# One prologue stage folded into its neighbours, and a query split that takes two blocks at a time

## What was changed

`stage_weights` is gone.

- Its constants, the loads of `wcat` and of the biases, `query_all`, PE's bias product and DVE's bias additions are now in `stage_project`, ahead of its loop. SP's order there is: rows of blocks 0 and 1, three loads of `wcat`, three biases, the destinations, zeros, two `rows_done`, then `wmix` and `rel_in`. PE waits for the three loads of `wcat` alone. DVE normalises block 0, makes `query_all`, normalises block 1, finishes `lane64` and `bound`, casts the destinations and adds the biases.
- The mean of `wmix` and the split of the relation table are now in `stage_tiles`, on DVE between line 545 and the wait for the gathered edges.
- POOL's split runs once in a turn, on two blocks: 4 operations on 512 columns in place of 8 on 256. `qr` has two blocks; `qf_used` rises once in a turn, after the second of the four operations, and DVE waits for `qf_used >= i + 1` with `i` the turn.

```diff
-def stage_weights(nc, A, M, R):
...
-            pe.wait_ge(loaded, 16 * n_loads)
-            pe.wait_ge(v_step, 5)
...
             for u in range(2):
                 sp.dma_start(x[:, u, :], x_d[u]).then_inc(x_in[u], 16)
+            for j, name in enumerate(("L0_gnn_Wq", "L0_gnn_Wk", "L0_gnn_Wv")):
+                sp.dma_start(wcat[:, :, j * C:(j + 1) * C], rows(A[name], KC)).then_inc(S["wcat_in"], 16)
+            for j, name in enumerate(("L0_gnn_bq", "L0_gnn_bk", "L0_gnn_bv")):
+                sp.dma_start(bias_in[:, j * C:(j + 1) * C],
+                             A[name].rearrange("(a n) -> a n", a=1).broadcast_to([P, C])).then_inc(S["bias_loaded"], 16)
             sp.dma_start(dst_i[:], A["dst"].rearrange("(p k) -> p k", p=EROWS)).then_inc(S["dst_in"], 16)
...
             for u in range(2):
                 rows_done(u, u)
+            sp.dma_start(M["wmix"][:], rows(A["mix_WkvT"], KC)).then_inc(M["mix_in"], 16)
+            for half in range(2):
+                sp.dma_start(M["rel_in"][half * 64:half * 64 + 64, :], A["L0_gnn_rel_w"]).then_inc(M["mix_in"], 16)
...
             dve.wait_ge(S["dst_in"], 16)
             nc.vector.tensor_copy(dst[:], dst_i[:]).then_inc(S["dst_cast"], 1)
+            dve.wait_ge(S["bias_loaded"], 48)
+            dve.wait_ge(S["bias_done"], 2)
+            fixed.mark(nc.vector.tensor_tensor(bias[:, 0:512], bias_in[:, 0:512], bias_ps[:, 0, :], ALU.add))
+            fixed.mark(nc.vector.tensor_tensor(bias[:, 512:768], bias_in[:, 512:768], bias_ps[:, 1, 0:256], ALU.add))
+            fixed.settle()
+            fixed.mark(nc.vector.tensor_scalar(bias[:, 0:C], bias[:, 0:C], D ** -0.5, None, ALU.mult))
...
-                    dve.wait_ge(S["qf_used"], g + 1)
+                    dve.wait_ge(S["qf_used"], i + 1)
...
+                st = Steps(pool, S["p_step"], i * PER)
+                part = lambda j: q3[:, bass.ds(i * 2, 2), j, :]
+                pool.wait_ge(S["qf_ready"], i * 2 + 2)
+                pool.nop(nofuse=True)
+                st.mark(nc.gpsimd.tensor_copy(part(0), qf[:]))
+                st.settle()
+                pool.nop(nofuse=True)
+                nc.gpsimd.tensor_tensor(qr[:], qf[:], part(0), ALU.subtract).then_inc(S["qf_used"], 1)
+                pool.wait_ge(S["qf_used"], i + 2)
+                pool.nop(nofuse=True)
+                st.mark(nc.gpsimd.tensor_copy(part(1), qr[:]))
+                st.settle()
+                pool.nop(nofuse=True)
+                st.mark(nc.gpsimd.tensor_tensor(part(2), qr[:], part(1), ALU.subtract))
+                st.settle()
...
+            pe.wait_ge(S["wcat_in"], 48)
+            pe.wait_ge(S["query_wide"], 2)
+            for b, (lo, n) in enumerate(((0, 512), (512, 256))):
+                for k in range(KC):
+                    last = nc.tensor.matmul(bias_ps[:, b, 0:n], query_all[:, k, :], wcat[:, k, lo:lo + n],
+                                            start=(k == 0), stop=(k == KC - 1))
+                last.then_inc(S["bias_done"], 1)
...
+            dve.wait_ge(M["mix_in"], 48)
+            heads = M["wmix"][:].rearrange("p k (h d) -> p k h d", d=MD)
+            st.mark(nc.vector.tensor_scalar(rel_s[:], M["rel_in"][:], 0.2, None, ALU.mult))
+            then(nc.vector.tensor_reduce(mean[:], heads, AX_X, ALU.add))
...
             dve.wait_ge(S["gathered"], 16 * TS_COLS)
```

More of the change, by code:

```diff
@@ L190, in stage_project @@
         sem = lambda name: ctx.enter_context(nc.semaphore(name))
+        query = sb("query", [P, KC])
+        query_all = sb("query_all", [P, KC, P])
+        bias_in = sb("bias_in", [P, 3 * C])
+        bias_ps = ctx.enter_context(nc.psum_tensor("bias_ps", [P, 2, 512], F32))
         x = sb("px", [P, 2, C])
@@ L288, in _ @@
             first = Steps(dve, S["v_step"])
-            for w in range(2):
-                dve.wait_ge(x_in[w], 16)
-                normalise(first, w, w)
+            dve.wait_ge(x_in[0], 16)
+            normalise(first, 0, 0)
+            dve.wait_ge(S["ones_set"], 2)
+            dve.wait_ge(S["query_set"], 16)
+            for k in range(KC):
+                nc.vector.tensor_scalar(query_all[:, k, :], M["ones"][:], query[:, k:k + 1], 0.1,
+                                        ALU.mult, ALU.mult).then_inc(S["query_wide"], 1)
+            dve.wait_ge(x_in[1], 16)
+            normalise(first, 1, 1)
+            dve.wait_ge(S["ident_set"], 5)
+            fixed.mark(nc.vector.tensor_scalar(M["lane64"][:], M["lane"][:], 64.0, -64.0, ALU.is_ge, ALU.mult))
+            fixed.mark(nc.vector.tensor_scalar(M["bound"][:], M["bound"][:], -0.5, None, ALU.add))
+            fixed.settle()
+            fixed.mark(nc.vector.tensor_tensor(M["lane64"][:], M["lane64"][:], M["lane"][:], ALU.add))
             dve.wait_ge(S["dst_in"], 16)
             nc.vector.tensor_copy(dst[:], dst_i[:]).then_inc(S["dst_cast"], 1)
+            dve.wait_ge(S["bias_loaded"], 48)
+            dve.wait_ge(S["bias_done"], 2)
+            fixed.mark(nc.vector.tensor_tensor(bias[:, 0:512], bias_in[:, 0:512], bias_ps[:, 0, :], ALU.add))
+            fixed.mark(nc.vector.tensor_tensor(bias[:, 512:768], bias_in[:, 512:768], bias_ps[:, 1, 0:256], ALU.add))
+            fixed.settle()
+            fixed.mark(nc.vector.tensor_scalar(bias[:, 0:C], bias[:, 0:C], D ** -0.5, None, ALU.mult))
+            fixed.settle()
             PER = 1
@@ L317, in _ @@
         def _(pool):
-            nc.gpsimd.memset(qr[:], 0.0).then_inc(S["qf_used"], 2)
-            pool.wait_ge(S["qf_used"], 2)
+            nc.gpsimd.memset(M["ident"][:], 0.0).then_inc(S["ident_set"], 1)
+            nc.gpsimd.memset(M["ones"][:], 1.0).then_inc(S["ones_set"], 1)
+            nc.gpsimd.memset(M["eps"][:], EPS).then_inc(S["ones_set"], 1)
+            pool.wait_ge(S["ident_set"], 1)
+            nc.gpsimd.affine_select(out=M["ident"][:], in_=M["ident"][:], compare_op=ALU.not_equal, fill=1.0,
+                                    base=0, pattern=[[-1, P]], channel_multiplier=1).then_inc(S["ident_set"], 1)
@@ L358, in count @@
                                      accum_out=M["count"][:, bass.ds(n, 1)]).then_inc(S["counted"], 1)
+            act.dma_start(query[:], A["L0_gnn_query_emb"].rearrange("(k p) -> p k", k=KC),
+                          allow_slow_non_contiguous=True).then_inc(S["query_set"], 16)
+            act.wait_ge(S["ones_set"], 2)
             deviation(0)
@@ L364, in _ @@
             act.wait_ge(S["dst_cast"], 1)
+            act.wait_ge(S["w_step"], 2)
             with act.Fori(0, TURNS) as i:
@@ L415, in stage_tiles @@
         sem = lambda name: ctx.enter_context(nc.semaphore(name))
+        mean = sb("wmean", [P, KC, 2 * MH])
+        rel_s = sb("rel_s", [P, D])
+        rel_1 = sb("rel_p1", [P, D], BF16)
+        rel_2 = sb("rel_p2", [P, D], BF16)
+        rel_3 = sb("rel_p3", [P, D], BF16)
+        rel_r1 = sb("rel_r1", [P, D])
+        rel_r2 = sb("rel_r2", [P, D])
         first_edge = sb("t_first_edge", [P, RBLK + 1])
@@ L545, in _ @@
             nc.vector.memset(M["src"][:, TS_ROWS:, :], 0.0).then_inc(S["cleared"], 1)
+            dve.wait_ge(M["mix_in"], 48)
+            heads = M["wmix"][:].rearrange("p k (h d) -> p k h d", d=MD)
+            st.mark(nc.vector.tensor_scalar(rel_s[:], M["rel_in"][:], 0.2, None, ALU.mult))
+            then(nc.vector.tensor_reduce(mean[:], heads, AX_X, ALU.add))
+            st.mark(nc.vector.tensor_copy(rel_1[:], rel_s[:]))
+            then(nc.vector.tensor_scalar(mean[:], mean[:], 1.0 / MD, None, ALU.mult))
+            st.mark(nc.vector.tensor_tensor(rel_r1[:], rel_s[:], rel_1[:], ALU.subtract))
+            for k in range(KC):
+                st.mark(nc.vector.tensor_tensor(heads[:, k], heads[:, k],
+                                                mean[:, k, :, None].broadcast_to([P, 2 * MH, MD]), ALU.subtract))
+            st.settle()
+            then(nc.vector.tensor_copy(rel_2[:], rel_r1[:]))
+            then(nc.vector.tensor_tensor(rel_r2[:], rel_r1[:], rel_2[:], ALU.subtract))
+            then(nc.vector.tensor_copy(rel_3[:], rel_r2[:]))
+            for j, part in enumerate((rel_1, rel_2, rel_3)):
+                st.mark(nc.vector.tensor_copy(M["rel3"][:, j, :], part[:]))
+            st.settle()
             dve.wait_ge(S["gathered"], 16 * TS_COLS)
```

42 lines of the change are left out of this document (20 added, 22 removed).

## The computation

```python
xn = _layernorm(x, axis=-1)
# inside the edge attention, with node_features = xn
enh = node_features + 0.1 * query_emb[None, :]
Q = (enh @ Wq + bq).reshape(N, H, D)
K = (enh @ Wk + bk).reshape(N, H, D)
V = (enh @ Wv + bv).reshape(N, H, D)
mod_k = K[src] + 0.2 * rel_w[edge_relations][:, None, :]
scores = jnp.einsum('ehd,ehd->eh', Q[dst], mod_k) / D ** 0.5
# inside the token mixing: keys and values lose their mean over the last axis
k, v = _inst_norm_lastdim(k), _inst_norm_lastdim(v)
```

## Baseline

| | |
|---|---|
| median of 3 runs | 2462.45 us (2461.45 to 2463.22) |
| the profiled execution, its own time | 2461.19 us |
| its span on the core | 2459.4 us |
| busy, share of the span | PE 80%, DVE 73%, POOL 60%, ACT 35% |
| first work of `stage_project`, of `stage_tiles` | 19.52 us, 188.19 us |
| first gather of `stage_scores` | 217.09 us |

### Its profile

One profiled execution on the slowest core, in us unless ns is written; L12 is line 12 of the kernel. 1 busy time (PEld: TensorE's weight loads), 2 busy tenths in 40 slices (PEclk: granted clock), 3 DMA queues, 4 the chain that ended last, 5 costly groups with the idle time before them and its releaser, 6 DMA issues. The chain is left out here.

```text
span 2459.4 us, 50773 instructions
## 1 busy us (share of the span) xinstructions
PE 1975.9 (80%) x11356; PEld 1409.3 (57%) x11357; DVE 1793.0 (73%) x3100; ACT 868.6 (35%) x2796; POOL 1476.1 (60%) x1460
## 2 busy tenths in 40 slices
PE   6993777776776777776756999999889999779996
PEld 3542544544444454454535877777655555468885
DVE  6765999999999999999967778888776665231111
ACT  3551111111111111111106777777535555432221
POOL 3665777777777777777741777777664441024342
PEclk9996888888888888888878999999999999889998
DMA  5666999999999999999996988888534552464451
GB/s 169 211 205 182 362 363 357 360 359 355 357 356 359 359 362 359 357 357 362 357 229 199 316 281 278 280 278 280 193 129 154 200 188 106 158 242 179 151 182 39
DMA packets 388110, 649.78 MB, mean 264 GB/s; under 512 B 40234, under 2 KB 235950, under 8 KB 387924
## 3 DMA queue, kind: packets, MB, share of 16 engines
q1 hardware_dynamic: 200132, 277.43, 34.6%
q0 software_dynamic: 77824, 262.55, 29.9%
q10 hardware_dynamic: 110096, 109.07, 12.6%
HBM read 471.00 MB, written 178.83 MB: 264 GB/s over the span
## 5 line engine op out<-in xcount | busy, mean ns | idle before, releaser
L758 POOL DMA_INDIRECT s_kv<-kv_d,s_index x832 | 792.6, 953 | 266.0 <-issue 237.6
L1399 PE MATMUL a_sum_ps<-a_w,a_is_dst 128*128 128x260 f32 x1760 | 402.9, 387 | 20.5 <-DVE sums L1370 11.8
L1312 POOL TENSOR_TENSOR a_w<-a_v,a_w 128x512 f32<-128x512 f32 x220 | 299.1, 1365 | 164.0 <-ACT a_w L1269 106.8
L1399 PEld LDWEIGHTS a_sum_ps<-a_w,a_is_dst 128*128 128x128 f32 x1760 | 328.2, 191 | 95.1 <-issue 24.7
L904 PE MATMUL s_q_ps<-q,s_is_dst 128*128 x2496 | 369.2, 305 | 10.4 <-DVE s_key L813 9.3
L857 PE MATMUL s_mv_ps<-s_mixed 128*128 128x128 f32 x416 | 104.3, 429 | 270.4 <-DVE s_mixed L793 270.4
L808 DVE TENSOR_TENSOR s_key<-s_kv,s_rel_ps 128x1024 f32<-128x1024 f32 x208 | 253.4, 1218 | 65.7 <-issue 43.8
L904 PEld LDWEIGHTS s_q_ps<-q,s_is_dst 128*128 128x128 bf16 x2496 | 254.1, 108 | 80.4 <-issue 12.6
L1285 ACT ACTIVATE a_w<-a_v,a_w 128x64 f32<-128x64 f32 x1100 | 285.8, 335 | 3.3 <-DMA a_v<-v_d 3.3
L1346 DVE SCALAR_TENSOR_TENSOR a_is_dst<-node_of,first_node,a_col_ps 128x256 f32<-128x256 f32 x440 | 209.2, 476 | 82.7 <-PE a_sum_ps L1399 65.0
L818 DVE TENSOR_REDUCE s_part<-s_key 128x16 f32<-128x1024 f32 x208 | 253.7, 1220 | 10.7
(11 more groups left out here) (310 smaller groups left out, 2959.3 us busy)
## 6 DMA issues: line engine op xcount, KB each, us to landing
a_v<-v_d SPq DMA_DIRECT2D x440, 256.0 KB, 3.8
v_d<-s_kv ACTq DMA_DIRECT2D x208, 512.0 KB, 6.6
s_local<-local_d SPq DMA_DIRECT2D x106, 256.0 KB, 5.9
xh_d<-h_hid SPq DMA_DIRECT2D x24, 1024.0 KB, 7.4
s_kind<-type_d SPq DMA_DIRECT2D x212, 64.0 KB, 6.6
s_kv<-kv_d,s_index POOLq DMA_INDIRECT x832
kv_d<-pkv SPq DMA_DIRECT2D x50, 256.0 KB, 2.0
wd<-in_L_ffn_Wd SPq DMA_DIRECT2D x8, 1024.0 KB, 12.0
```

The costliest lines, as they stand in the source:

```text
L758: nc.gpsimd.indirect_dma_start(out=kv[:, g * GROUP + b, :], out_offset=None, in_=R["kv"], in_offset=bass.IndirectOffsetOnAxis(ap=index[:, ...
L1312: nc.gpsimd.tensor_tensor(heads(w[:, at, mine, 0:C]), heads(v[:, g, mine, :]), w[:, at, mine, C:, None].broadcast_to([P, len(tiles), H, D] ...
L1399: ins = nc.tensor.matmul(sum_ps[(g * PAIRS + k) % BANKS][:], is_dst[:, g % WRING, 2 * k + u, :], w[:, g % WRING, 2 * k + u, :], start=(u = ...
```

## Forecast, written ahead of the run

Bounds: waiting for nine loads at the start, POOL's pace in the loop, POOL's tail at the end. Gains of 15.3 + 4.5 + 0.4 = 20.2 us from 2461.19 gave 2441.0, forecast as median 2441.5; range 2433 to 2450.

## Measured

Change in run time: -0.86%.

The changed kernel took 2443.84 us in the median of four runs (2438.15 to 2444.45), the kernel before 2462.58 (2461.45 to 2463.22) beside it: ratio 0.9914, interval 0.9901 to 0.9926. That is 18.7 us less; forecast were 2441.5 and a range from 2433 to 2450. The profiled execution is the fastest of the four, 2438.15, with a span of 2436.4. Against before's profiled execution it is 23.0 us less by its own time. The first gather of the edge scores starts at 195.55 us in place of 217.09, so 21.5 us are gained ahead of that gather.

What follows compares the result with a forecast made beforehand.

Steps and rivals of the forecast that it cites:

- The start: Before the project loop: block 1's query read at 17.2 us in place of 32.56, a gain of 15.3 us.
- The three waits removed: At the start: no wait for six unneeded loads, no engine meeting, no mean and relation work ahead of the bias.
- I cost all that at nothing: At the start: DVE's cast and bias additions, and `wmix` and `rel_in` issued behind `rows_done`, were to delay nothing.
- The loop: Project loop: one stretched write per turn, 0.24 us late; a pair 6.02 against 6.21, gaining 4.5 us over 24 pairs.
- free at 5.78: Project loop's best bound: subtraction ends before DVE's normalising write is due, 5.78 us a pair, gain 10.3 us.
- The end: After the last query read: POOL through in 5.0 us, not 6.14; 0.4 us gained, ends 0 and 1.1.
- The tile stage: DVE's added 6.5 us hidden in an idle stretch of 9.20 us, 2.7 to spare, so cost 0.
- Rival D: Tile stage: the gathers stand still during DVE's added work and move by 6.5 us; 2448.0 us, chance 0.04.
- A: Project loop: runs free at 5.78 us a pair, 5.8 us more gain; 2435.7 us, chance 0.17.
- B: Project loop: POOL's operations cost exactly double, 6.28 us a pair, loop loses 1.7; 2447.7 us, chance 0.13.
- E: Project loop: POOL's new form runs at the dearest rows' rate, 33 us more than now; 2479 us, chance 0.03.
- C: Start gains only 11 to 12.4 us, by low clock or late `wcat`; 2444.4 to 2445.7 us, chance 0.10.

Runs made afterwards that it cites:

- Run 6: Changed kernel with DVE's bias additions ahead of the cast of the destinations; 2441.63 us against 2462.74 before, ratio 0.9915.
- run 10: Changed kernel with the loads of `wmix` and `rel_in` issued behind the project loop; 2439.96 us against 2459.97 before, ratio 0.9921.
- Run 5: Changed kernel with POOL's first subtraction in two halves and a wait between them; 2443.47 us against 2462.74 before, ratio 0.9925.
- run 9: Changed kernel with the first subtraction in two halves, a wait between, each half signalling its own block; 2437.37 us against 2459.97 before, ratio 0.9909.
- Run 8: Changed kernel with the `wmix` mean and relation table split behind the wait for the edges, uncovered; 2449.81 us against 2462.74 before, ratio 0.9949.
- run 12: Changed kernel with bias additions first, `wmix` late, gap and two signals, destinations still loaded behind the biases; 2437.27 us against 2461.87 before, ratio 0.9903.
- run 2: Changed kernel with POOL's split put back to one block per operation, only the dissolved stage kept; 2451.42 us against 2460.51 before, ratio 0.9965.
- run 4: Changed kernel with POOL's first subtraction in two halves, no wait between them; 2444.36 us against 2460.51 before, ratio 0.9932.
- run 7: Changed kernel with bias additions first, destinations loaded ahead of the biases, and a gap between subtraction halves; 2441.40 us against 2462.74 before, ratio 0.9913.
- run 11: Changed kernel with bias additions first, destinations loaded ahead of biases, `wmix` late, gap and two signals; 2433.84 us against 2459.97 before, ratio 0.9894.
- run 3: Kernel before with only POOL's two-block split added, weight stage kept; 2452.31 us against 2460.51 before, ratio 0.9971.

## Looking back

### Why the prediction was right, by its steps

**The start, forecast 15.3, measured 32.56 - 19.01 = 13.6 us.** The three waits removed and the fast first product came as forecast (12.23 us, 1.88 long). The start of that product, forecast at 12.3, owes something to luck: the bias product began at 7.32 and not 6.8, and took 5.07 us and not 5.49. The step that failed is "I cost all that at nothing", on DVE's order: the cast was put at 10.9 from the old distance of 7.1 us, and came at 13.92. The additions, ready to run at 12.4, stood behind it, 1.8 us of PE. Run 6 took that away (14.49 in place of 16.12). So the destinations' load was mis-sized, 9.2 us after its issue where 6.2 was the old figure, and run 10 shows that `wmix` is not the reason. In run 1, the same kernel again, the product after that pause took 2.42 us in place of 1.96, and block 1's query read came 1.0 us later (20.01), 0.5 of it by this. Other runs with the pause had up to 3.75 us for the product (below). The prediction weighed a low clock for the first product alone, not for this one.

**The loop, forecast 4.5, measured 149.04 - 141.12 = 7.9 us.** The mechanism was the right one: the write stretched in odd blocks alone, ended 0.14 after POOL's subtraction, and the product came late once a turn, by 2.98 - 2.89 = 0.09 and not 0.24. The term that was mis-sized is POOL's cast, 0.61 and not 0.70; the subtraction was 1.157 against 1.18. Run 5 shows that POOL makes the stretch, run 9 that nothing else stands between 5.88 and 5.79. The bound "free at 5.78" was real and reachable. A cut that removed the stretch alone gave nothing, because it moved the rise of `qf_used` to 0.1 us too late.

**The end, forecast 0.4, measured 0.5.** SP's last store went out at 163.59, before POOL's last operation had begun (163.73), and landed 2.0 us later, after POOL's end (164.88). The prediction had named that store as the next to be late.

**The tile stage, forecast 0, measured 0.4 us lost.** The cover held (3.43 of 9.20 left, 2.7 forecast). Rival D happened to one gather of eight, 0.49 us of it. Run 8 shows what the cover is worth: 5.9 us at line 511.

**The sum.** 13.55 + 7.92 + 0.49 - 0.42 = 21.54 us, the 217.09 - 195.55 seen at the first gather; forecast were 20.2. The start gave 1.7 less than forecast and the loop 3.4 more. That the total was off by only 1.3 is in part luck: the two misses point opposite ways. That the median gain is 18.7 and not 21.5 lies in executions other than the profiled one. Two causes were seen: PE's clock after the pause, and the untouched stages behind, which took from 2239.7 to 2248.5 us from the first gather to the end over the profiles of all these runs. What moves those is open; no run was aimed at it.

**The rivals.** A had a chance of 0.17 and was a little nearer than the forecast: 5.88 lies 0.10 from its 5.78 and 0.14 from 6.02. B and E fell: POOL's operations cost 1.52 times (cast) and 1.72 times (subtraction) the old ones for twice the columns. C was the nearest to what the start did, by another cause than the two named.

### What to carry to other kernels

Where work of another stage is put ahead of a loop, list for each engine what stands in front of each instruction that the loop waits for. Here a cast that the first query read didn't need held the bias that it did need, and the pause of 2.1 us that followed cost another 1.6 us in clock in three executions of four. Where two engines exclude each other, a longer operation of one stretches the other's. Cutting it helped here only with a wait between the pieces, and then the signal that those pieces give was the next to look at. Two waits that end within 0.1 us of each other have to be removed together.

### What the runs showed that I had not expected

The product after PE's pause, by the length of the pause (end of block 0's value product to start of block 1's product). The product (four matmuls) takes 1.96 us at the 2.4 GHz level. The step is from block 1's to block 2's query read, 2.89 to 3.02 when undisturbed.

| pause us | product us | step us | run |
|---|---|---|---|
| 0.53 | 1.96 | 2.89 | 12 |
| 1.83 | 1.96 | 2.99 | first profile |
| 2.08 | 1.96 | 2.98 | 10 |
| 2.08 | 2.42 | 4.11 | 1 |
| 2.09 | 2.44 | 3.99 | 9 |
| 2.11 | 2.65 | 3.79 | 2 |
| 2.88 | 3.62 | 3.02 | 5 |
| 2.95 | 3.49 | 2.98 | 8 |
| 3.62 | 3.75 | 4.04 | 4 |

Product and step together lost 1.5 to 1.7 us in runs 1, 2, 5, 8 and 9, 2.9 in run 4, and nothing in the first profile and run 10. Of two pauses of 2.08 us one cost 1.6 and one nothing, so the length of the pause alone doesn't decide it. In run 4 the granted clock stood at 0.50, the 1.2 GHz level, from 17 to 21 us. In runs 6, 7 and 11 the pause was 0.59, 0.36 and none, and the product took 1.95 to 1.96. The bias product too varied, from 4.15 to 5.49 us. Where it was short (4.15 to 4.35 in runs 8, 4 and 5) the pause behind it was long, since the destinations' cast came at 13.68 to 14.53 whatever PE did.

The exclusion held over a sequence: DVE's write waited for two POOL operations issued without a wait between them and ended 0.15 us after the second, though it was due before the first had ended (run 4). The Trainium skill (SBUF — State Buffer, Who interferes with whom) states the exclusion for a whole instruction; the trace bears that out for one operation (the write ended 0.14 to 0.16 us after POOL's in each of 25 turns). By that rule the write would have gone in between the two operations of run 4, and there it waited through the second too.

One of the eight gathers, issued at 178.69 while DVE subtracted the mean of `wmix` (two operands in SBUF, 178.07 to 180.42), took 1.47 us and not 0.98. So did the same one in all ten other profiles with that work beside the gathers (1.46 to 1.48). In the kernel before and in runs 3 and 8, where that work runs elsewhere, none did. No run moved that subtraction alone, so that it is the cause is likely and not shown.
